# Graph attention layer: position of the score gathers, sizes of the first and last batches, order of early loads

## The diff under test

The score gathers move from before unit 8 to before unit 12. Batches are 11, nine of 12, 6, 6 instead of 7, ten of 12, 4. Edge chunk 4 moves on VectorE from the prologue into the loop (`VP` 5 to 4). SyncE waits for the first source windows before it loads x. Norm blocks end with 5, 3, 3 units instead of one of 5; the last block gives VectorE four tiles of a unit instead of two; `rstd` and `shift` have three buffers instead of two. The last batch's alpha transpose comes three steps later.

```diff
-SCORES_AT = 8
+SCORES_AT = 12
-    VP = 5
+    VP = 4
-    for size in [7] + [B] * 10 + [4]:
+    for size in [11] + [B] * 9 + [6, 6]:
...
-    blocks = [range(a, min(a + RB, NU)) for a in range(0, NU, RB)]
+    blocks = []
+    at = 0
+    for size in [RB] * 20 + [5, 3, 3]:
+        blocks.append(range(at, at + size))
+        at += size
...
+    ALPHA = {batch[-1] + (2 if k < len(batches) - 1 else 5): k for k, batch in enumerate(batches)}
...
             for c in range(2, VP):
                 load_edge(sp, c)
+            sp.wait_ge(src_win_in[0], 16 * NB)
             for u in range(PRELOAD):
                 load_x(sp, u)
...
             nc.vector.tensor_copy(src_f[:, NB:2 * NB, :], src_1[:, :, :]).then_inc(src_f_ready, 1)
-            for part in range(2):
-                dve_edges(v, 4, part)
...
         def v_norms(u):
-            return 2 if NORM[u] >= NU and u != TAIL else 0
+            if u == TAIL or NORM[u] < NU:
+                return 0
+            return 4 if u in blocks[-1] else 2
...
-                if j >= 2:
-                    v.wait_ge(normed, blocks[j - 2][-1] + 1)
+                if j >= 3:
+                    v.wait_ge(normed, blocks[j - 3][-1] + 1)
...
-                if t - 1 in rows_from:
-                    pe_alpha_cols(pe, rows_from[t - 1])
+                if t in ALPHA:
+                    pe_alpha_cols(pe, ALPHA[t])
...
-                if t - 2 in rows_from:
-                    act_w(act, rows_from[t - 2])
+                if t - 1 in ALPHA:
+                    act_w(act, ALPHA[t - 1])
```

More of the change, by code:

```diff
@@ L91, in gnn_layer @@
             AGG[u] = max(AGG.get(u - 1, -1) + 1, batch[-1] + 4)
-    blocks = [range(a, min(a + RB, NU)) for a in range(0, NU, RB)]
+    blocks = []
[3 more added lines that the diff above has]
+        at += size
+    assert at == NU
     block_of = {u: j for j, block in enumerate(blocks) for u in block}
@@ L254, in gnn_layer @@
         error = sb("error", [P, K])
-        rstd = sb("rstd", [P, 2, K])
-        shift = sb("shift", [P, 2, K])
+        rstd = sb("rstd", [P, 3, K])
+        shift = sb("shift", [P, 3, K])
         t_bank = [pb(f"t_bank{i}") for i in range(2)]
@@ L1005, in dve_rstd @@
                 v.wait_ge(finish_step, base + 4)
-                if j >= 2:
-                    v.wait_ge(normed, blocks[j - 2][-1] + 1)
-                    at_least(v, normed_v, normed_by_v(blocks[j - 2][-1]))
-                nc.vector.scalar_tensor_tensor(out=rstd[:, j % 2, 0:t], in0=error[:, 0:t], scalar=1.5, in1=root[:, 0:t],
+                if j >= 3:
+                    v.wait_ge(normed, blocks[j - 3][-1] + 1)
+                    at_least(v, normed_v, normed_by_v(blocks[j - 3][-1]))
+                nc.vector.scalar_tensor_tensor(out=rstd[:, j % 3, 0:t], in0=error[:, 0:t], scalar=1.5, in1=root[:, 0:t],
                                                op0=ALU.add, op1=ALU.mult).then_inc(finish_step, 1)
@@ L1012, in dve_rstd @@
                 v.wait_ge(finish_step, base + 5)
-                nc.vector.scalar_tensor_tensor(out=shift[:, j % 2, 0:t], in0=mean2[:, 0:t], scalar=-0.5,
-                                               in1=rstd[:, j % 2, 0:t], op0=ALU.mult, op1=ALU.mult).then_inc(rstd_ready, 1)
+                nc.vector.scalar_tensor_tensor(out=shift[:, j % 3, 0:t], in0=mean2[:, 0:t], scalar=-0.5,
+                                               in1=rstd[:, j % 3, 0:t], op0=ALU.mult, op1=ALU.mult).then_inc(rstd_ready, 1)
         def act_root(act, j):
@@ L1029, in act_norm @@
             tile = x_tiles(u, k).rearrange("p k d -> p (k d)")
-            ins = nc.scalar.activation(tile, tile, ACT.Identity, scale=rstd[:, j % 2, at:at + 1],
-                                       bias=shift[:, j % 2, at:at + 1])
+            ins = nc.scalar.activation(tile, tile, ACT.Identity, scale=rstd[:, j % 3, at:at + 1],
+                                       bias=shift[:, j % 3, at:at + 1])
             if k == tiles(u) - v_norms(u) - 1:
@@ L1040, in dve_norm @@
             tile = x_tiles(u, k).rearrange("p k d -> p (k d)")
-            ins = nc.vector.tensor_scalar(tile, tile, rstd[:, j % 2, at:at + 1], shift[:, j % 2, at:at + 1],
+            ins = nc.vector.tensor_scalar(tile, tile, rstd[:, j % 3, at:at + 1], shift[:, j % 3, at:at + 1],
                                           ALU.mult, ALU.add)
```

## The computation

```python
z_node = x @ Wn.T
logits = (z_node[src] @ a_src) + (z_node[dst] @ a_dst) + (edge @ We.T) @ a_e
e = leaky_relu(logits, 0.2)
alpha = softmax of e over the edges of one dst
h = segment_sum(alpha[:, None] * z_node[src], dst)
out = layernorm(x + h)
```

## Baseline

| what | us |
|---|---|
| median of 3 runs | 831.77 (827.89 to 832.82) |
| profiled execution, its own time | 832.91 |
| its span in the trace | 831.1 |
| VectorE (DVE) busy | 733.5 (88%) |
| TensorE (PE) busy | 687.8 (83%) |
| ScalarE (ACT) busy | 570.5 (69%) |
| GpSimd (POOL) busy | 537.6 (65%) |

### One profiled run, no edit

The page is one execution under the profiler, slowest core; times in us unless marked ns, Lnnn a source line. Parts: engine busy times, 40 slices in busy tenths (PEclk is TensorE's granted clock), DMA queues, the critical chain, the costliest instruction groups (busy, mean ns, idle before and its releaser), DMA issues.

```text
span 831.1 us, 18767 instructions
## 1 busy us (share of the span) xinstructions
PE 687.8 (83%) x5448; PEld 601.4 (72%) x5448; DVE 733.5 (88%) x3714; ACT 570.5 (69%) x1496; POOL 537.6 (65%) x557
## 2 busy tenths in 40 slices
PE   6954326787988998998998998998998999998892
PEld 5953225676877887887887887887887878876671
DVE  3788434889988999999999999999999999999894
ACT  2222103267568888888887887887887888886577
POOL 3477357777777777777777777777777777750000
PEclk9998556897989999999999999999999999999897
DMA  8897739436666987987987987997987987962336
GB/s 271 266 238 216 194 80 281 117 80 180 155 179 182 253 250 200 255 240 209 252 238 208 257 237 209 254 234 213 254 241 202 259 231 200 258 188 69 95 115 195
DMA packets 246695, 171.54 MB, mean 206 GB/s; under 512 B 16691, under 2 KB 236208, under 8 KB 246560
## 3 DMA queue, kind: packets, MB, share of 16 engines
q1 hardware_dynamic: 228592, 130.66, 56.0%
q0 software_dynamic: 17424, 35.73, 17.4%
q10 hardware_dynamic: 576, 3.93, 1.3%
HBM read 117.88 MB, written 52.79 MB: 205 GB/s over the span
## 4 chain that ended last, share of the span: by engine, by line
DVE 45%; PE 23%; POOL 9%; issue 7%; DMA 7%; ACT 4%; SPq 4%; ACTq 0%; DVEq 0%; POOLq 0%
DVE select L944 12%; PE y_bank L961 9%; DVE junk L792 9%; DVE bn L975 8%; POOL src_rows L373 7%; PE y_bank L956 7%; DVE match L823 5%; SPq L367 3%; ACT x_ring L1030 3%; PE z_bank L774 2%; DMA rel_bc<-rel_rows 2%; PE t_bank L759 2%; PE row_bank L839 2%; DVE x_ring L577 1%; DVE s_inv L909 1%
## 5 line engine op out<-in xcount | busy, mean ns | idle before, releaser
L373 POOL DMA_INDIRECT src_rows<-in_x,src_cols x522 | 509.7, 976 | 159.3 <-issue 158.2
L961 PEld LDWEIGHTS y_bank<-zs_ring,select 128*128 128x128 f32 x2086 | 277.9, 194 | 70.9 <-issue 3.8
L1030 ACT ACTIVATE x_ring<-x_ring,shift,rstd 128x128 f32<-128x128 f32 x736 | 317.8, 487 | 0.5 <-DVE shift L1013 0.5
L961 PE MATMUL y_bank<-zs_ring,select 128*128 128x128 f32 x2086 | 278.2, 277 | 0.0
L956 PE MATMUL y_bank<-x_ring,ident 128*128 128x384 f32 x520 | 218.6, 503 | 19.5 <-DVE select L944 19.3
L975 DVE BATCH_NORM_STATS2 bn<-x_ring 128x6 f32<-128x128 f32 x780 | 216.9, 281 | 5.7 <-ACT x_ring L968 5.5
L944 DVE TENSOR_SCALAR select<-node_iota,rel_cols,w_cols 128x256 f32<-128x256 f32 x522 | 214.9, 412 | 3.1 <-ACT w_cols L935 1.7
L792 DVE CUSTOM_DVE_ANT_0 junk<-x_ring,v_dst_row 128x128 bf16<-128x128 f32 x780 | 213.6, 277 | 1.7 <-issue 1.3
L968 ACT ACTIVATE x_ring<-y_bank 128x384 f32<-128x384 f32 x260 | 126.2, 485 | 111.3 <-PE y_bank L961 110.2
L774 PE MATMUL z_bank<-wn_v,src_t 128*128 128x129 f32 x1044 | 149.2, 290 | 1.4 <-ACT zs_ring L782 1.4
L766 ACT ACTIVATE src_t<-t_bank 128x512 f32<-128x512 f32 x131 | 77.7, 593 | 93.1 <-PE t_bank L759 93.1
(11 more groups left out here) (141 smaller groups left out, 332.3 us busy)
## 6 DMA issues: line engine op xcount, KB each, us to landing
x_ring<-in_x SPq DMA_DIRECT2D x130, 384.0 KB
out<-x_ring SPq DMA_DIRECT2D x130, 384.0 KB, 4.0
rel_bc<-rel_rows SPq DMA_DIRECT2D x130, 128.0 KB, 3.6
x_ring<-in_edge_attr SPq DMA_DIRECT2D x9, 960.0 KB, 5.9
src_rows<-in_x,src_cols POOLq DMA_INDIRECT x522
x_ring<-in_edge_attr ACTq DMA_DIRECT2D x4, 960.0 KB, 6.2
rows_ring<-window_rows SPq DMA_DIRECT2D x10, 48.4 KB
window_rows<-x_ring SPq DMA_DIRECT2D x2, 195.0 KB, 5.6
```

Of the source, the lines that this page charges most:

```text
L373: pool.indirect_dma_start(out=src_rows[:, u % GR, w, :], out_offset=None, in_=x[:, :], in_offset=bass.IndirectOffsetOnAxis(ap=src_cols[:, ...
L961: last = nc.tensor.matmul(bank[:, m * D:(m + 1) * D], select[:, u % 2, 2 * i + j, (m - j) * P:(m - j + 1) * P], zs_ring[:, u % ZR, 2 * i + ...
L1030: ins = nc.scalar.activation(tile, tile, ACT.Identity, scale=rstd[:, j % 2, at:at + 1], bias=shift[:, j % 2, at:at + 1])
```

## Timing with the edit

The edit cost 2.5% of the run time.

| what | before | after |
|---|---|---|
| median, us | 830.98 (827.89 to 832.82) | 850.74 (849.24 to 856.63) |
| ratio | 1 | 1.025 (95%: 1.020 to 1.030) |
| profiled execution, its own time / span, us | 832.91 / 831.1 | 856.63 / 854.5 |
| TensorE (PE) busy, us | 687.8 | 712.4 |
| VectorE (DVE) busy, us | 733.5 | 737.8 |

The kernel became 2.5% slower. VectorE does about the same work; TensorE, with the same 5448 matmuls, is busy 24.6 us longer. In the chain that ended last TensorE now has 44% of the span and VectorE 34%, where VectorE had 45% and TensorE 23%. The profiled execution is the longest of the four.

The account below looks back on a forecast made before the run. The prediction took VectorE to pace the kernel after the first 150 us, so only earlier idle time could be won. 832 less 10 (start) less 2 (end) gave 820 us, range 810 to 831.

Parts of the forecast that it names:

- VectorE is busy 197.28 of 200 us in the steady part, so only its idle time before that can be won back: After the first 150 us VectorE's own work sets the pace; the change acts only before that.
- The four units' gathers fit into GpSimd's wait for the scores, and its queue comes forward by 12 us: At the start, 16 gathers (20 us) mostly fill GpSimd's 16.1 us wait; the gather queue comes about 12 us earlier.
- Rel rows land at 157 us, and four light steps more than pay for it: 10 us ahead: Rel load nearer 157 than 148 us; four light steps (about 2.3 us each) done meanwhile; VectorE 10 us ahead entering steady work.
- The end gains 2 us: At the end, TensorE's alpha wait (about 2 us) goes and four normalisations (about 1.6 us) leave ScalarE: 2 us in all.
- The strongest other way, 834 us by later loads: At the start, x and rel loads slip to 165 us or more, VectorE lacks light steps; 834 us, no separate chance.

## Looking back

### Why the prediction was wrong

Forecast were 820 us and a range from 810 to 831; measured were 850.74. The main cause of the slowdown is a coincidence of steps. VectorE has two chains of small instructions that each come once in six loop steps: the norm chain, which makes `rstd` and `shift` of a block of units, and the split chain, which splits the dots of six units for TensorE's small matmuls. Before, they were two steps apart; the first batch of eleven units instead of seven moved the split by four steps onto the norm chain's. TensorE, which needs the split early in the next step, then waits 1.0 us on average (12.5 us in 12 waits, 1.5 at most) where it waited 0.4 us (5.7 in 13, 0.5 at most), and its granted clock falls to 0.50 for a few matmuls behind most of them; the mean granted clock from 300 to 700 us is 0.94 instead of 1.00. Twelve steps took 64.47 us instead of 61.40. The longer waits themselves are about 1.2 of these 3.07 us (two splits, each 1.04 us less 0.44); that the slower matmuls behind them are most of the rest is an estimate, in line with TensorE's 24.6 us of additional busy time for the same matmuls. Three measurements show it: moving the norm blocks alone, with the rest of the change kept, gave 834.28 us; putting the chains together in the kernel before, with nothing else changed, gave 850.63 us; and letting TensorE do its aggregation before the matmuls that need the split gave 837.06 us.

Point by point:

- *VectorE is busy 197.28 of 200 us in the steady part, so only its idle time before that can be won back.* This is the step that failed. It took the time of the steady part as given by VectorE's sum of work and so as untouched by the change. It did not ask which chains share a step. The sum of work hardly changed (737.8 us busy after 733.5), but which chores share a step did, and twelve steps grew from 61.40 to 64.47 us. Moving the norm blocks back out of that step took 16.5 of the 19.8 us away.
- *The four units' gathers fit into GpSimd's wait for the scores, and its queue comes forward by 12 us.* Half right. The queue behind the score gathers came forward by 7.4 us (unit 12's first gather at 128.85 us instead of 136.25). But the score gathers themselves came 12.2 us later, since the last unit ahead of them waited 5.87 us for TensorE. The position in the queue is enough for this: with the blocks moved and the chunk put back into the prologue they came at 118.24 us, only 1.4 us earlier than without the chunk put back. The moved chunk would nearly have been enough too: the scores' write was issued at 110.7 us instead of 101.4, and with the 7.1 us that it took to land before, the gathers could not have started before about 117.8 us (an estimate).
- *Rel rows land at 157 us, and four light steps more than pay for it: 10 us ahead.* This term of the sum was mis-sized: it measured about 3. They landed at 160.83 us. Up to that landing VectorE idled 45.0 us from 59 us on, about where the loop begins (102 less 57.02 busy); before it was 45.3 us up to the landing at 148 us (89 less 43.68): the four steps were done, but in time that was added. What remained was a tighter stretch after it, with 2.9 us idle to unit 31 (243.5 us) instead of 5.1 (243.1 us). Over units 36 to 47 the changed kernel was ahead by 3.1 us on average; with the blocks moved and one last batch it was 5.0. Not all of that need be the start's: the kernel before with nothing but its norm blocks moved was ahead by 1.3 us over the same units.
- *The end gains 2 us.* The wrong sign for the two batches of six. The late alpha transpose did remove TensorE's wait for the last batch's alpha, but not the waiting: before, TensorE waited 2.19 us for that alpha and 1.16 us for select behind it, afterwards 3.63 us for select. And with one batch more VectorE makes the chain of small softmax steps once more, for which TensorE waited 2.3 us in the kernel with the blocks moved. A single last batch in that kernel took 824.47 us instead of 834.28; the traces show 5.3 us of these 9.8 between units 113 and 130, where that additional wait lies. The moved normalisations were not run alone.
- *The strongest other way, 834 us by later loads.* It named the start; what made the kernel slower was elsewhere.

In steps, the measured medians go from 830.98 to 824.47 us (the change without shared step and second short batch, 6.5 less), to 834.28 (two last batches, 9.8 more, of which the traces place 5.3), to 850.74 (blocks as in the change, 16.5 more). These are differences of successive kernels, so they add up by themselves and check nothing. The rest of the change was worth something, though how much of it the start was not tried alone; the batch sizes that came with it cost more.

### What to carry to other kernels

In a software-pipelined loop with chores of different periods, list for each chore the step it falls on before moving a boundary: here two chores that came to share a step cost about 3 us in every twelve steps, though the engine's sum of work hardly changed. Where one engine sits close to its limit, look at who waits for it in the fullest step, and give the waiting engine other work ahead of its wait. Splitting a batch to shorten a tail repeats its fixed serial chain, which is worth pricing where no other work hides it.

### What the hardware showed that was not expected

A wait of 1.48 us, followed by 1.36 us of small matmuls, was followed by a granted clock of 0.50, while in the kernel before a longer wait of 2.3 us for alpha left it at 1.00, as these windows show (the wait lies in the first; the granted clock is the third number from the end):

```profile
500.00:504.00 4.00, 1.66 (x15) 1.42 (x14) 4.00 (x16) 1.24 (x4) 3.09 (x4) 1.00 0.45 107
504.00:508.00 4.00, 4.00 (x31) 3.47 (x30) 4.00 (x22) 3.94 (x12) 3.09 (x4) 1.00 0.85 254
```

The Trainium skill's page "TensorE: Matmul & The Clock Gate", section "HAM oscillation — how this bites in real kernels", tells of a kernel whose waits made the clock fall so that the work behind each wait began at the lower rate. The trace agrees in part for the wait of 1.48 us: a lower clock followed, but the work right behind the wait still had a granted clock of 0.98 (490 to 492 us). It does not agree for the wait of 2.3 us. Behind waits of 0.98 and 1.10 us for the split the next group of aggregation matmuls kept its 1.05 us, behind one of 0.82 us it took 1.42 us. The length of the wait alone did not decide; what did was not isolated here.
